# Third weight matrix: its preparation on VectorE moved from between the rotations into the first groups of attention

## The chip, the cores and the metric

The kernel runs on one core of a Trainium2 chip. The metric is the device time of one execution in microseconds (us). Five engines work side by side, each through its own list of instructions in order: PE (TensorE, matrix products and transposes), DVE (VectorE), ACT (ScalarE), POOL (GpSimd) and SP (SyncE, which issues the DMAs). They wait for each other on semaphores only. The kernel is written out engine by engine, so the order of each list is fixed by hand.

## The reference

Two layers on x of shape 2 x 512 x 512. Layer 0 is attention with rotated queries and keys, then a feed-forward block whose three weight matrices are first rounded to a table of 16 values per block of 64 weights. Layer 1 is a state-space scan and a block of low-rank experts. What matters here is the start of layer 0:

```python
q = _rope(xq, cos, sin); k = _rope(xk, cos, sin)        # 32 query heads, 8 key heads of 16
scores = einsum('bqhd,bkhd->bhqk', q, k) / sqrt(D)
probs = softmax(scores); out = einsum('bhqk,bkhd->bqhd', probs, v)
...
absmax = max(abs(flat), axis=1)                         # flat: blocks of 64 weights of w1, w2, w3
normalized = flat / where(absmax == 0, 1, absmax)
dq = NF4_CODE[searchsorted(bounds, normalized)] * absmax
h = silu(x @ dq1.T) * (x @ dq2.T); y = h @ dq3.T
```

## The kernel before

**Rotations.** The 1024 tokens are 8 tiles of 128. PE makes queries, keys and values of a tile (L1232, 16 products), DVE adds the bias and rotates (`rope(i)`: L489, L497, L498, L501, L502), ACT copies the values (L1019). PE's tile i waits until rotation i - 2 has been read. After rotation 7 and its value copy PE begins attention.

**The preparation of w3.** It works in place on the raw matrix (128 partitions x 5504 values) and has five parts in `w3_prepare`. Parts 0 and 1 take the absolute maxima of the blocks of one half each (L511). Part 2 copies the maxima, replaces zeros and takes reciprocals (L514, L516, L518, L520). Parts 3 and 4 multiply one half each by its reciprocals (L524), and each raises the semaphore `w3_v`. ACT waits for both before it compares w3 with the first edge of the table.

**Attention.** Sixteen groups (2 batches x 8 key heads), 4 token tiles t and 4 heads j in each. A loop variable n runs from -3 on every engine. In step n PE first turns the stacked queries and keys of group n + 3 (L1253; DVE copies them out of PSUM in `evac_stack`, L574). It makes score rows of group n + 2 (L1262), of which DVE takes the maximum (`row_max`, L567). It makes score columns of group n (L1280), which ACT exponentiates (`exps`, L1027), and the products with the values (L1291). DVE finishes group n - 2 (`finish`, L586 to L592) behind the first row maximum of a step, so from n = 2 on. Score rows use two PSUM banks: row product m waits for the reduction of m - 2. Column product m waits for the exponential of m - 2. POOL splits the maxima of a group (L952) when its 16 reductions are done, PE turns them (L1270), ACT copies them (L1088) and SP spreads them by DMA (L414), ahead of the columns of that group.

**Early edges, beside attention.** Three tiles of weights are already rounded during attention, 15 edges each: s = 0 to 14 belong to the first tile of w1 and w2, s = 15 to 44 to two tiles of w3. ACT makes a sign per edge (`sign`, L1044) and scales it (`signs`, L1064), POOL sums them (`sums`, L914). `signs` emits `sign(s + 1)` ahead of its own scaling of s, 0.625 edges a slot, where a slot is one (n, t): `early(slot)` = slot * 45 // 72 with slot = 4 (n + 3) + t. So `sign(15)`, the first on w3, is emitted in the slot n = 2, t = 3, between the two exponentials of that slot.

Of the kernel before, what the change touches and what calls it, by code (L numbers as in the profile page):

```python
# [24 lines left out]
TS_ = S // P  # L25
# [4 lines left out]
REP = H // KV  # L30
# [148 lines left out]
def build(nc, x, cst, wqkv, bqkv, w1, w2, w3, w_in, conv, wx, lnw, wdt, acol, w_out, base_w, base_b, lora_a, lora_b, out):  # L179
    ctx = ExitStack()  # L180
    with ctx:
# [10 lines left out]
        def bank(b, n=1, rows=P):  # L192
            return psum[0:rows, b * BANK:(b + n) * BANK]
# [247 lines left out]
        def _(dve):  # L441
# [21 lines left out]
            def normalise(k, tiles=range(NT)):  # L463

                for i in tiles:
                    if i % TS_ == 0:
                        dve.wait_ge(ln_rstd, 2 * k + i // TS_ + 1)
                    if NT * k + i >= 2:
                        dve.wait_ge(ln_tr, NT * k + i - 1)
                    V.tensor_scalar(XN[:, i % 2, :], X[:, i, :], MV[:, i, 0:1], RSTD[:, i:i + 1],  # L470
                                    ALU.subtract, ALU.mult).then_inc(ln_xn, 1)
# [12 lines left out]
            def rope(i):  # L484
                base = (i % 2) * 2 * BANK
                dve.wait_ge(qkv_done, i + 1)
                if i == 0:
                    dve.wait_ge(ld_qkv, 32)
                own.step(V.tensor_tensor(psum[:, base:base + 768], psum[:, base:base + 768], BQ, ALU.add))  # L489
                own.wait()  # L490
                ps = psum[:, base:base + QK].rearrange("p (h d) -> p h d", d=HD)
                t = i % TS_
                cos, sin = (const(n)[:, t * HD:t * HD + HD].unsqueeze(1).broadcast_to([P, QK // HD, HD])
                            for n in ("cos", "sin"))
                if i:
                    dve.wait_ge(rope_done, i)
                own.step(V.tensor_tensor(QC, ps, cos, ALU.mult))  # L497
                V.tensor_tensor(QS, ps, sin, ALU.mult).then_inc(rope_read, 1)  # L498
                dve.wait_ge(rope_read, i + 1)
                r = R[:, i, :].rearrange("p (h d) -> p h d", d=HD)  # L500
                V.tensor_tensor(r[:, :, 0:HD // 2], QC[:, :, 0:HD // 2], QS[:, :, HD // 2:HD], ALU.subtract)  # L501
                V.tensor_tensor(r[:, :, HD // 2:HD], QS[:, :, 0:HD // 2], QC[:, :, HD // 2:HD], ALU.add)\  # L502
                 .then_inc(rope_done, 1)

            def w3_prepare(part):

                blocks = W3F.rearrange("p (n k) -> p n k", k=BLK)
                if part < 2:
                    half = slice(43 * part, 43 * part + 43)
                    dve.wait_ge(ld_w3, 16)  # L510
                    own.step(V.tensor_reduce(AM3[:, 0, half], blocks[:, half], AXX, ALU.max, apply_absolute_value=True))  # L511
                elif part == 2:
                    own.wait()
                    own.step(V.tensor_copy(AMX.rearrange("p g b -> p (g b)").rearrange("p (n k) -> p n k", k=2),  # L514
                                           AM3[:, 0, :].unsqueeze(2).broadcast_to([P, 86, 2])))
                    own.step(V.tensor_scalar(AM3[:, 1, :], AM3[:, 0, :], 0.0, None, ALU.is_equal))  # L516
                    own.wait()
                    own.step(V.tensor_tensor(AM3[:, 2, :], AM3[:, 0, :], AM3[:, 1, :], ALU.add))  # L518
                    own.wait()
                    own.step(V.reciprocal(AM3[:, 3, :], AM3[:, 2, :]))  # L520
                else:
                    half = slice(43 * (part - 3), 43 * (part - 3) + 43)
                    own.wait()
                    V.tensor_tensor(blocks[:, half], blocks[:, half],  # L524
                                    AM3[:, 3, half].unsqueeze(2).broadcast_to([P, 43, BLK]), ALU.mult).then_inc(w3_v, 1)

            def prepare(h):

                n = ht_rows(h)
                am = AM[0:n, h % RING]  # L530
                raw = WR[0:n, h % RING].rearrange("p w e -> p (w e)").rearrange("p (b k) -> p b k", k=BLK)
                dve.wait_ge(ld_w12[h % RING], 32 * (h // RING + 1))
                if h >= RING:
                    dve.wait_ge(dq_done, 2 * (h - RING + 1))
                own.step(V.tensor_reduce(am[:, 0, :], raw, AXX, ALU.max, apply_absolute_value=True))
                own.wait()
                own.step(V.tensor_scalar(am[:, 1, :], am[:, 0, :], 0.0, None, ALU.is_equal))
                own.wait()
                own.step(V.tensor_tensor(am[:, 2, :], am[:, 0, :], am[:, 1, :], ALU.add))
                own.wait()  # L540
                V.reciprocal(am[:, 3, :], am[:, 2, :]).then_inc(am_done, 1)

            def first_tile():

                dve.wait_ge(am_done, 1)
                for w in range(2):
                    v = WR[:, 0, w, :].rearrange("p (b k) -> p b k", k=BLK)
                    V.tensor_tensor(v, v, AM[:, 0, 3, w * (E // BLK):(w + 1) * (E // BLK)].unsqueeze(2)
                                    .broadcast_to([P, E // BLK, BLK]), ALU.mult).then_inc(nf_v, 1)

            for i in range(NT):
                rope(i)
                if i < 2:
                    normalise(0, (TS_ + 2 + i,))
                if i == 1:
                    prepare(0)
                    first_tile()
                if i >= 3:
                    w3_prepare(i - 3)

            def row_max(g, t, j):

                if t == 0 and j == 0 and g >= 2:
                    dve.wait_ge(ms_ready, g - 1)
                n = (g * TS_ + t) * REP + j
                dve.wait_ge(max_ps, n + 1)
                V.tensor_reduce(MX[:, g % 2, t, j:j + 1], bank(n % 2), AXX, ALU.max, negate=True).then_inc(max_read, 1)  # L567

            def evac_stack(g, r):

                n = 3 * g + r
                dve.wait_ge(sk_tr, n + 1)
                w = 2 if r < 2 else 1
                V.tensor_copy(QT[0:KROWS, g % 4, 2 * r:2 * r + w, :],  # L574
                              bank(7)[0:KROWS].bitcast(BF16)[:, 0:w * S].rearrange("p (s t) -> p s t", s=w))\
                 .then_inc(qt_ev, 1)

            def finish(g):

                b, kv = g // KV, g % KV  # L580
                dve.wait_ge(et_tr, g + 1)
                o_ps = bank(7).rearrange("p (t j d) -> p t j d", t=TS_, d=32)
                if g:
                    dve.wait_ge(et_used, g)
                    dve.wait_ge(x_attn, g)
                own.step(V.reciprocal(REC, o_ps[:, :, :, HD]))  # L586
                own.wait()
                V.tensor_tensor(TMP, o_ps[:, :, :, 0:HD],
                                REC.unsqueeze(3).broadcast_to([P, TS_, REP, HD]), ALU.mult).then_inc(et_used, 1)
                dve.wait_ge(et_used, g + 1)  # L590
                xs = X[:, TS_ * b:TS_ * b + TS_, REP * HD * kv:REP * HD * kv + REP * HD]
                V.tensor_tensor(xs, xs, TMP.rearrange("p t j d -> p t (j d)"), ALU.add).then_inc(x_attn, 1)  # L592

            for n in range(-3, NG + 2):
                for t in range(TS_):
                    for j in range(REP):
                        if 0 <= n + 2 < NG:
                            row_max(n + 2, t, j)
                        if j == 0 and t and 0 <= n + 3 < NG:
                            evac_stack(n + 3, t - 1)  # L600
                        if j == 0 and t == 0 and 0 <= n - 2:
                            finish(n - 2)
                    if n == NG - 1:
                        if t == 0:
                            statistics(1, 0)
                        else:
                            prepare(t)
# [202 lines left out]
            for m in range(UNITS):  # L810
                k, n = m // NS, m % NS
# [742 lines left out]
```

## Time and profile before

| | us |
|---|---|
| median of 3 runs | 1507.42 |
| lowest and highest | 1506.09, 1508.77 |
| the profiled execution's own time | 1506.38 |
| span of its trace | 1504.6 |
| DVE busy | 1171.3 (78%) |
| PE busy | 1251.7 (83%) |
| ACT busy | 755.4 (50%) |
| POOL busy | 557.2 (37%) |

Times in the trace count from the start of the span. The rotations end at about 68 us; attention lies from there to about 352 us. The views used below are the timeline (start, duration, engine, line, operation, and in brackets how long the engine had been idle and who ended it), the stretches (busy time of each engine between two times, with the clock granted to PE as a share of its full speed), and the chain of waits, which is followed back from the last instruction of the program and printed in order of time. Where the timeline merges neighbours into one row ("x2"), the duration is that of all of them.

### The profile page before, as it was taken

The numbers are of one execution on the slowest core, as the hardware profiler recorded it, in microseconds if no ns is written. First come the engines' busy times: TensorE is split into PE (matmuls) and PEld (weight loads), VectorE is DVE, ScalarE is ACT, GpSimd is POOL, SyncE is SP. The second block draws the span as 40 slices with busy tenths as digits, with TensorE's granted clock in tenths as the row PEclk, the third lists the DMA queues.
The fourth block names the chain that finished last, engine by engine and source line by source line (L and its number), as shares of the span: only waits on it lengthen the run. The fifth ranks groups of instructions, "written<-read, shape, count | busy, mean of one in ns | idle before, by whom it ended". The sixth has DMA issues, their size and how long they took to land.

```text
span 1504.6 us, 13261 instructions
## 1 busy us (share of the span) xinstructions
PE 1251.7 (83%) x3960; PEld 514.2 (34%) x3960; DVE 1171.3 (78%) x1548; ACT 755.4 (50%) x926; POOL 557.2 (37%) x566
## 2 busy tenths in 40 slices
PE   6788888886678989887999687888788778788998
PEld 3433333322333434333444122222222222234643
DVE  7878888868999999975233799999999999923311
ACT  1248888887988789731111545445444444400100
POOL 0376666641000000000000177777777787710000
PEclk9859999998889999998999599899989989999799
DMA  6000000000000000003000000000010000020000
GB/s 244 1 1 2 1 2 2 2 2 14 15 28 21 18 0 1 0 1 127 0 0 0 0 0 0 1 0 1 0 57 0 1 0 1 0 95 0 1 28 28
DMA packets 16741, 26.21 MB, mean 17 GB/s; under 512 B 7488, under 2 KB 7744, under 8 KB 15904
## 3 DMA queue, kind: packets, MB, share of 16 engines
q1 hardware_dynamic: 16672, 25.37, 4.9%
q8 instruction: 33, 0.54, 0.2%
q14 instruction: 36, 0.29, 0.1%
HBM read 23.13 MB, written 2.10 MB: 17 GB/s over the span
## 4 chain that ended last, share of the span: by engine, by line
PE 37%; DVE 21%; issue 19%; POOL 16%; ACT 5%; DMA 1%; SPq 1%; POOLq 0%; DVEq 0%; ACTq 0%
POOL arena L998 15%; PE psum L1412 7%; DVE arena L636 4%; PE psum L1512 4%; PE psum L1458 3%; DVE arena L567 3%; DVE arena L790 3%; PE psum L1376 3%; PE psum L1262 3%; PE psum L1361 3%; PE psum L1291 2%; PE psum L1473 2%; ACT arena L1076 2%; PE psum L1280 1%; PE psum L1232 1%
## 5 line engine op out<-in xcount | busy, mean ns | idle before, releaser
L1458 PE MATMUL psum<-arena 128*128 128x512 f32 x512 | 309.9, 690 | 92.3 <-POOL arena L998 91.7
L998 POOL TENSOR_TENSOR arena<-arena 128x512 f32<-128x512 f32 x256 | 328.8, 1290 | 86.7 <-DVE arena L790 85.8
L790 DVE TENSOR_TENSOR_SCAN arena<-psum,arena 128x512 f32<-128x512 f32 x256 | 310.2, 1212 | 0.0
L1192 ACT ACTIVATE psum<-arena 128x512 f32<-128x512 f32 x256 | 176.9, 692 | 247.6 <-DVE arena L790 223.4
L1076 ACT ACTIVATE arena<-arena 128x1024 f32<-128x1024 f32 (+2 forms) x210 | 223.9, 1107 | 51.2 <-DVE arena L636 37.7
L636 DVE SCALAR_TENSOR_TENSOR arena<-arena 128x1024 f32<-128x1024 f32 (+2 forms) x182 | 207.0, 1188 | 0.0
L567 DVE TENSOR_REDUCE arena<-psum 128x1 f32<-128x512 f32 x256 | 169.8, 685 | 41.8 <-PE psum L1262 39.4
L1458 PEld LDWEIGHTS psum<-arena 128*128 128x128 f32 x512 | 94.0, 210 | 249.9 <-POOL arena L998 225.7
L1376 PE MATMUL psum<-arena 128*128 128x512 f32 (+1 forms) x352 | 164.9, 630 | 16.1 <-ACT arena L1111 16.1
L783 DVE TENSOR_TENSOR arena<-arena,psum 128x512 f32<-128x512 f32 x256 | 169.6, 663 | 4.0 <-PE psum L1451 3.7
L897 POOL TENSOR_TENSOR arena<-arena 128x4 f32<-128x4 f32 x8 | 8.9, 1114 | 423.8 <-DVE arena L460 423.8
L1027 ACT ACTIVATE arena<-psum 128x1024 f32<-128x1024 f32 x128 | 125.9, 1021 | 38.5 <-PE psum L1280 38.4
L914 POOL TENSOR_TENSOR arena<-arena 128x1024 f32<-128x1024 f32 x42 | 98.8, 2352 | 106.4 <-ACT arena L1064 106.4
L1262 PE MATMUL psum<-arena 96*128 96x512 bf16 x256 | 104.4, 415 | 14.1 <-DVE arena L567 13.5
L1412 PE MATMUL psum<-arena 128*128 128x512 f32 x256 | 111.1, 592 | 0.8 <-ACT arena L1009 0.8
L1451 PE MATMUL psum<-arena 80*128 80x512 bf16 x256 | 106.3, 417 | 1.4 <-issue 1.4
L1376 PEld LDWEIGHTS psum<-arena 128*128 128x128 f32 (+1 forms) x352 | 69.5, 200 | 108.1 <-issue 87.8
L1361 PE MATMUL psum<-arena 128*128 128x512 f32 (+1 forms) x176 | 85.9, 641 | 11.9 <-issue 8.9
L1280 PE MATMUL psum<-arena 98*128 98x512 bf16 x256 | 77.6, 385 | 16.2 <-ACT arena L1027 12.9
L977 POOL TENSOR_TENSOR arena<-arena 128x512 f32<-128x512 f32 x16 | 20.3, 1266 | 174.8 <-DVE arena L775 174.8
L1009 ACT ACTIVATE arena<-psum 128x512 f32<-128x512 f32 x32 | 19.0, 597 | 128.9 <-PE psum L1218 128.9
L738 DVE TENSOR_SCALAR arena<-psum,arena 128x1024 f32<-128x1024 f32 x8 | 10.7, 1343 | 78.2 <-PE psum L1412 78.2
(153 smaller groups left out, 1495.2 us busy)
## 6 DMA issues: line engine op xcount, KB each, us to landing
arena<-w SPq DMA_DIRECT2D x20, 256.0 KB, 3.0
arena<-w_in SPq DMA_DIRECT2D x1, 4096.0 KB, 12.9
arena<-w SPq DMA_DIRECT2D x1, 2752.0 KB, 19.0
arena<-x SPq DMA_DIRECT2D x2, 1024.0 KB, 9.3
arena<-arena SPq DMA_DIRECT2D x128, 1.0 KB, 1.7
arena<-w_out SPq DMA_DIRECT2D x1, 2048.0 KB, 9.0
arena<-lora_b SPq DMA_DIRECT2D x1, 2048.0 KB, 9.7
out<-arena SPq DMA_DIRECT2D x8, 256.0 KB, 2.0
```

The lines of the kernel that those rows point to most:

```text
L567: V.tensor_reduce(MX[:, g % 2, t, j:j + 1], bank(n % 2), AXX, ALU.max, negate=True).then_inc(max_read, 1)
L636: V.scalar_tensor_tensor(acc, mark, step, acc, ALU.mult, ALU.add).then_inc(done, 2)
L783: V.tensor_tensor(DB[m % 3], DU[:, m // NS % 2, :], bank(m % 3), ALU.mult).then_inc(dbu_done, 1)
L790: V.tensor_tensor_scan(HS[m % 4], bank(3 + m % 3), DB[m % 3], 0.0, ALU.mult, ALU.add)\
L998: G_.tensor_tensor(G[:, m % GN, :], HS[m % 4], CR[:, m % NS, b * S:b * S + S], ALU.mult).then_inc(g_done, 1)
L1076: A.activation(like(MARK[:, t % NMARK], unit), src, ACT.Sign, scale=float(SIGNS[i][0]), bias=const("edge_bias", src.shape[0])[:, i:i + 1]) ...
L1192: A.activation(bank(3 + m % 3), D[:, k % 2, :], ACT.Exp, scale=AC[:, NS * (k // NB) + n:NS * (k // NB) + n + 1])\
L1262: T.matmul(bank(n % 2), QT[0:KROWS, g % 4, j, t * P:t * P + P], QT[0:KROWS, g % 4, REP, :], start=True, stop=True).then_inc(max_ps, 1)
L1361: mm = T.matmul(bank(6 + k % 2), HT[0:n, h, i * P:i * P + P], DQ3[0:n, h, :], start=(h == lo), stop=(h == hi - 1))
L1376: mm = T.matmul(bank(2 + 2 * w + b)[0:n], DQT[:, h % 2, w, c, 0:n], XNT[:, c, b * S:b * S + S], start=(c == 0), stop=(c == EC - 1))
L1412: mm = T.matmul(bank(2 * half + b), WI[:, e, half * DI + c * P:half * DI + c * P + P], XNT[:, e, b * S:b * S + S], start=(e == 0), stop=(e ...
L1458: T.matmul(bank(6 + k % 2), ident, G[:, m % GN, :], start=(n == 0), stop=(n == NS - 1)).then_inc(ysum, 1)
```

## The change

The five calls of `w3_prepare` leave the loop of the rotations, where part i - 3 stood behind rotation i for i = 3 to 7. They go into DVE's attention loop: part n + 2 stands behind the last row maximum of group n + 2, at the end of the steps n = -2, -1, 0, 1 and 2. The instructions are the same; no other engine's list is changed.

```diff
@@ -555,8 +555,6 @@
                 if i == 1:
                     prepare(0)
                     first_tile()
-                if i >= 3:
-                    w3_prepare(i - 3)
 
             def row_max(g, t, j):
 
@@ -600,6 +598,8 @@
                             evac_stack(n + 3, t - 1)
                         if j == 0 and t == 0 and 0 <= n - 2:
                             finish(n - 2)
+                        if j == REP - 1 and t == TS_ - 1 and 0 <= n + 2 < 5:
+                            w3_prepare(n + 2)
                     if n == NG - 1:
                         if t == 0:
                             statistics(1, 0)
```

## Rows read from the trace of the kernel before

**Rows 1.** The chain of waits between 40 and 72 us: start, duration, what.
```profile
62.55 2.51 issue
...
71.47 0.61 DVE arena L574
```

**Rows 2.** The timeline of DVE and PE in the rotations: start, duration, engine, line.
```profile
46.98 0.97 DVE L489 TENSOR_TENSOR psum<-psum,arena 128x768 f32<-128x768 f32 x1 [0.37 <-PE psum L1232]
51.16 3.00 DVE L511 TENSOR_REDUCE arena<-arena 128x43 f32<-128x2752 f32 x1
57.47 0.24 DVE L514 COPY arena<-arena 128x172 f32<-128x172 f32 x1
58.15 0.69 DVE L520 RECIPROCAL arena<-arena 128x86 f32<-128x86 f32 x1
68.45 3.02 DVE L524 TENSOR_TENSOR arena<-arena 128x2752 f32<-128x2752 f32 x1
68.17 1.06 PE L1253 MATMUL psum<-arena 128*96 128x128 bf16 x8 [5.69 <-ACT arena L1019]
```

**Rows 3.** Three stretches of attention: start:end, length, busy time by engine, granted clock.
```profile
75.90:104.20 28.30, 21.78 (x77) 8.43 (x77) 23.66 (x39) 8.40 (x9) 20.74 (x30) 0.50 0.01 1
104.20:120.20 16.00, 15.30 (x82) 5.60 (x80) 12.00 (x20) 13.31 (x15) 9.68 (x16) 0.82 0.01 2
120.20:135.50 15.30, 13.70 (x92) 5.28 (x92) 11.90 (x20) 12.57 (x15) 9.66 (x16) 1.00 0.02 2
```

**Rows 4.** The timeline of DVE where step n = -2 ends.
```profile
89.10 1.29 DVE L567 TENSOR_REDUCE arena<-psum 128x1 f32<-128x512 f32 x2 [0.17 <-PE psum L1262]
...
92.02 0.69 DVE L567 TENSOR_REDUCE arena<-psum 128x1 f32<-128x512 f32 x1 [0.17 <-PE psum L1262]
```

**Rows 5.** The timeline of DVE and PE where step n = -1 ends.
```profile
103.49 1.36 DVE L567 TENSOR_REDUCE arena<-psum 128x1 f32<-128x512 f32 x2 [0.17 <-PE psum L1262]
105.98 1.06 PE L1262 MATMUL psum<-arena 96*128 96x512 bf16 x2
```

**Rows 6.** The timeline of DVE, POOL and PE where step n = 0 ends.
```profile
119.54 1.94 DVE L567 TENSOR_REDUCE arena<-psum 128x1 f32<-128x512 f32 x3 [0.63 <-PE psum L1262]
120.21 2.35 POOL L914 TENSOR_TENSOR arena<-arena 128x1024 f32<-128x1024 f32 x1 [0.16 <-ACT arena L1064]
121.62 0.38 PE L1262 MATMUL psum<-arena 96*128 96x512 bf16 x1
```

**Rows 7.** The timeline of DVE, POOL and PE where step n = 1 ends.
```profile
134.80 1.42 DVE L567 TENSOR_REDUCE arena<-psum 128x1 f32<-128x512 f32 x2 [0.41 <-PE psum L1262]
135.60 2.35 POOL L914 TENSOR_TENSOR arena<-arena 128x1024 f32<-128x1024 f32 x1 [3.35 <-ACT arena L1064]
136.87 1.36 DVE L592 TENSOR_TENSOR arena<-arena 128x256 f32<-128x256 f32 x1
138.98 0.38 PE L1262 MATMUL psum<-arena 96*128 96x512 bf16 x1 [0.60 <-DVE arena L567]
```

**Rows 8.** The timeline of DVE late in attention, where POOL is idle.
```profile
353.10 0.42 DVE L592 TENSOR_TENSOR arena<-arena 128x256 f32<-128x256 f32 x1
```

**Rows 9.** The timeline of ACT, DVE and PE where steps n = 2, 3 end.
```profile
149.56 1.16 ACT L1044 ACTIVATE arena<-arena 128x1024 f32<-128x1024 f32 x1
151.07 1.42 DVE L567 TENSOR_REDUCE arena<-psum 128x1 f32<-128x512 f32 x2 [0.63 <-PE psum L1262]
152.72 0.59 PE L1280 MATMUL psum<-arena 98*128 98x512 bf16 x2 [0.37 <-ACT arena L1027]
155.13 0.38 PE L1262 MATMUL psum<-arena 96*128 96x512 bf16 x1 [0.61 <-DVE arena L567]
167.18 1.42 DVE L567 TENSOR_REDUCE arena<-psum 128x1 f32<-128x512 f32 x2 [0.41 <-PE psum L1262]
```

**Rows 10.** Two stretches after the last tile's products, columns as in rows 3.
```profile
62.50:66.00 3.50, 0.00 (x0) 0.00 (x0) 3.50 (x2) 0.00 (x0) 0.00 (x0) 0.93 0.00 0
66.00:68.00 2.00, 0.00 (x0) 0.00 (x0) 1.93 (x4) 0.36 (x2) 0.00 (x0) 0.50 0.00 0
```

## The prediction, made before the result was known

> **What bounds the kernel now.** I read the stretches first, then the chain of waits over the rotations and the first steps of attention, then the timeline at the five places where the parts arrive. The chain says what the removal can give: behind the last tile's products (62.55) it waits 2.51 us, which is DVE in part 3, and later it runs through part 4 until the first copy of a stack at 71.47 [rows 1]. Parts 0 and 1 cost less there: after part 0 DVE still waits 0.37 us for PE [rows 2].
>
> The stretches say what the new place has to spare [rows 3]. In steps n = -2 and -1 (75.9 to 104.2) DVE is busy 23.66 of 28.3 us, PE's clock is 0.50, and the two take turns. From n = 0 on no engine is full: in step n = 1, PE works 13.70, ACT 12.57 and DVE 11.90 of 15.3 us. That looks like 3.4 us of room on DVE in each step. It isn't room for one block of 3 us: PE may run only two score rows ahead of DVE, and then stops with all that stands behind in its list, the score columns for ACT among them. The other engines' idle time is made of the same hand-overs. So I follow each part to the first PE instruction that is late.
>
> **What the removal gives.** Without part 3, rotation 7 starts when PE has done tile 7, 2.51 us earlier [rows 1]. The first turn of a stack on PE, at 68.17, goes to 65.66 and takes 1.06 [rows 2]. DVE, no longer in part 4, copies it at about 66.8 and not at 71.47: **-4.65 us**. The five parts are 13.4 us of DVE work (3.0 x 4, and 1.37 for part 2 from 57.47 to 58.84) [rows 2], so 8.8 of them were hidden behind PE's tiles and other engines.
>
> **What the five parts cost in their new place.** A block of 3.02 us is taken as 3.05 with its hand-over. Times are those of the trace of before; all that was late earlier shifts both sides alike.
>
> *Part 0, end of n = -2.* The last maximum of group 0 ends at 89.75 (the first of the two from 89.10), and the fourth of group 1 starts at 92.02 [rows 4]. With the block between, two score rows lie ready, the third is made while the second is reduced, and the fourth starts at 89.75 + 3.05 + 3 x 0.65 + 0.1 = 94.85. **+2.8 us**; only 0.25 is hidden.
>
> *Part 1, end of n = -1.* The last maximum ends at 104.18. PE's product at 105.98 waits for the reduction behind it [rows 5], which ends at 104.18 + 3.05 + 0.65 = 107.9; the next product is 0.15 later still. **+2.1 us**. The cover is PE's first score columns; ACT gets ahead by 2 us there and waits later.
>
> *Part 2, end of n = 0.* It starts at 120.2, and alone would end at 121.57; PE's product at 121.62 [rows 6] would then wait for a reduction that ends at 122.25: +0.65. But POOL's sum runs from 120.21 to 122.56 [rows 6], and part 2 has an addition with two inputs from SBUF. The nearest row is the last instruction of `finish`, of the same kind: 0.42 us where POOL is idle [rows 8], 1.36 us where it starts inside a POOL sum (135.60 to 137.95), and then it ends 0.28 after that sum [rows 7]. So I let the addition end after 122.56, and part 2 near 123.55 (about 1.0 of its 1.37 is left). The product goes to 124.25: **+2.6 us**. Both ends, 0.65 and 2.6, stay in the range.
>
> *Part 3, end of n = 1.* Here `finish` already follows behind the next maximum, and PE's product at 138.98 waits 0.60 us for the reduction behind it [rows 7]. No cover is left, so the whole block counts: **+3.05 us**.
>
> *Part 4, end of n = 2.* This one also adds a wait. ACT's first sign on w3 starts at 149.56 [rows 9] and needs both products. DVE can only start part 4 after the last maximum at 151.75 and ends it at 154.8. So the sign starts 5.3 us late, and behind it in ACT's list stand the scaling of edge 14 (which POOL's sum and the split of the maxima wait for) and the exponentials that PE's columns at 152.72 need. PE stops there 5.3 us. DVE does its `finish` meanwhile, so the 0.61 us that PE waited for it at 155.13 [rows 9] come back: **+4.65 us**.
>
> *The clock.* PE idles some 5.7 us in that stop (from its last score row, about 152.3, to 158.0). Before attention it sat idle from 62.5, and its clock fell shortly before 66 [rows 10]. I expect it to fall from 2.4 to 1.2 GHz again. Step n = 0 began with the low clock, its mean 0.82 [rows 3], so low for 5.8 us, and took 16.0 us where n = 1 took 15.3: **+0.7 us**. The bounds are 0 (it stays up) and 2.9 (half of 5.8, if PE set every microsecond).
>
> **Sum:** -4.65 + 2.8 + 2.1 + 2.6 + 3.05 + 4.65 + 0.7 = +11.25 us. On the profiled execution's 1506.38 that is 1517.6. Its time lies 1.04 under the median of the runs, 1507.42, so I predict 1518.7. Nothing later takes the delay back: no transfer or timer has a fixed date, and the rest of the program follows the end of attention. SP's and POOL's lists aren't passed by anything that moves, but both wait longer: POOL for edge 14, SP for the next maxima.
>
> **The skill's rule.** The rows show the 0.42 and 1.36 us above. The Trainium skill, "SBUF — State Buffer", section "SBUF: two separate sides", says that a VectorE instruction with two SBUF inputs and a GpSimd instruction share a pair of ports, and that the one that starts first holds it to its end. By this part 3 too could lose: a POOL sum starts at 135.60, 0.1 us after part 3 would [rows 7]. I take this as a rival below.
>
> **The rivals.**
>
> *POOL first.* If POOL's sum starts ahead of part 3, the block starts only at 137.95: +2.35. `finish` then runs free, 0.42 instead of 1.36 [rows 7, 8]: -0.94. That gives +1.4, so 1520.1. Against it stands that DVE would be ready 0.1 us earlier. Chance 0.15.
>
> *The clock stays up.* PE's idle time ahead of attention shrinks from 5.6 to about 3 us, and the clock fell some 3 us into the old one [rows 10]. If it stays at 2.4 GHz, the turns in n = -2 and -1 get shorter. At most DVE becomes the bound, 28.3 - 23.66 = 4.6 us [rows 3]; I take 3, and the loss of 0.7 at the later stop vanishes too: about 1515. For it: PE is back at work at about the time at which the clock fell in the old gap. Against: its work between the turns is thin. Chance 0.15.
>
> *Half hidden.* `finish` is DVE work of 2.1 us (136.2 to 138.2) that begins with n = 2. Step n = 1, without it, took 15.3 us; step n = 3 took 16.1 (151.75 to 167.86) [rows 7, 9]. Only 0.8 of 2.1 showed. If the parts hide in the same ratio, 13.4 x 0.38 = 5.1 us stand against -4.65, and ACT's stop at part 4 is swallowed: 1507.9, no change. Against it: `finish` has used that cover up before part 3 comes, and parts 0 and 1 lie where DVE has none. Chance 0.09.
>
> *All hidden (the other side).* If DVE's idle 3.4 us in a step can really be gathered into one block, because ACT works off what it has in hand while DVE is away, every part is free and the 4.65 us remain: 1502.8. It decides from the point where PE and ACT have 3 us of work that needs no new maximum. The two banks hold 1.3 us of reductions, and ACT's sign needs part 4 itself. Chance 0.06.
>
> **How the numbers follow.** The forecast has 0.55. Together with "POOL first" and "clock stays up" that is 0.85 for slower, less 0.01 for a clock effect so large that it cancels. A measurement of this kernel tells 0.2%, 3 us, from no change: faster 0.07, same 0.09, slower 0.84. The low end of the range is all low bounds together (part 2 at 0.65, the clock up at its full 4.6 and no loss at the stop): 1518.7 - 1.95 - 4.6 - 0.7 = 1511.4, and a little under it for a partial cover, 1510. The high end is the clock at 2.9 and POOL first: 1518.7 + 2.2 + 1.4 = 1522.3, so 1523.
>
> **What would show it.** Right: DVE's first copy of a stack near 66.8; no DVE block between the rotations, and waits for PE before each; the split of group 0's maxima 4.7 us earlier, that of group 2's roughly where it was; the chain of waits through L511 and L524 in attention; ACT idle some 5 us before the sixteenth sign, with DVE's L524 as the releaser, and PE idle behind it; the rest of the trace shifted by about 11 us. Wrong: steps n = -2 to 2 as long as before, or a sign on w3 that starts without a wait. A shift of the whole in the scan or the experts would mean that something else moved.

## The result, and the profile after

| | before | after |
|---|---|---|
| median of 4 runs each, us | 1506.76 | 1525.02 |
| lowest and highest, us | 1503.20, 1508.77 | 1520.54, 1525.35 |
| the profiled execution's own time, us | 1506.38 | 1525.25 |
| span of its trace, us | 1504.6 | 1523.5 |
| PE busy, us | 1251.7 | 1262.0 |
| DVE busy, us | 1171.3 | 1173.0 |

The ratio of the changed kernel to the one before is 1.0117, with a 95% interval of 1.009 to 1.0144: 17.6 us slower (by the medians 18.3, by the two traces 18.9). The forecast was 1518.7, slower by 11.25, with 1523 as the upper end. In the new code `row_max` is L565 (was L567), `evac_stack` L572 (L574), and `finish` L584 to L590 (L586 to L592). L511 to L524 and the lines of the other engines keep their numbers.

The timeline of the changed kernel at the end of the rotations and at parts 0 and 1 (start, duration, engine, line, operation, idle time before and who ended it):

```profile
62.40 0.97 DVE L489 TENSOR_TENSOR psum<-psum,arena 128x768 f32<-128x768 f32 x1 [1.68 <-PE psum L1232]
...
65.52 0.62 PE L1253 MATMUL psum<-arena 128*96 128x128 bf16 x8 [3.16 <-ACT arena L1019]
66.17 0.69 DVE L572 COPY arena<-psum 96x1024 bf16<-96x1024 bf16 x1 [0.29 <-PE psum L1253]
...
70.49 1.29 DVE L565 TENSOR_REDUCE arena<-psum 128x1 f32<-128x512 f32 x2 [0.70 <-PE psum L1262]
...
84.25 3.01 DVE L511 TENSOR_REDUCE arena<-arena 128x43 f32<-128x2752 f32 x1
...
88.00 1.18 PE L1262 MATMUL psum<-arena 96*128 96x512 bf16 x2 [2.94 <-DVE arena L565]
...
101.30 3.01 DVE L511 TENSOR_REDUCE arena<-arena 128x43 f32<-128x2752 f32 x1
...
105.05 1.18 PE L1262 MATMUL psum<-arena 96*128 96x512 bf16 x2 [1.67 <-DVE arena L565]
```

DVE now waits for PE ahead of rotation 7 (1.68 us). PE turns the first stack at 65.52 and not at 68.17 [rows 2], and takes 0.62 us for it and not 1.06, because its clock has not yet fallen. The first copy of a stack starts at 66.17, before at 71.39 (the timeline; the chain of waits in [rows 1] has it at 71.47). Parts 0 and 1 stand where the diff puts them, and behind each PE stops, for 2.94 and 1.67 us.

The same view at parts 2, 3 and 4:

```profile
120.54 2.39 POOL L914 TENSOR_TENSOR arena<-arena 128x1024 f32<-128x1024 f32 x1 [0.16 <-ACT arena L1064]
120.63 2.35 DVE L516 TENSOR_SCALAR arena<-arena 128x86 f32<-128x86 f32 x1
...
124.69 0.38 PE L1262 MATMUL psum<-arena 96*128 96x512 bf16 x1 [2.58 <-DVE arena L565]
...
124.99 1.68 PE L1291 MATMUL psum<-arena 128*32 128x512 f32 x8
...
140.10 3.02 DVE L524 TENSOR_TENSOR arena<-arena 128x2752 f32<-128x2752 f32 x1
...
140.29 5.04 POOL L914 TENSOR_TENSOR arena<-arena 128x1024 f32<-128x1024 f32 x1 [3.34 <-ACT arena L1064]
...
143.86 0.38 PE L1262 MATMUL psum<-arena 96*128 96x512 bf16 x1 [2.00 <-DVE arena L565]
...
146.37 0.58 PE L1262 MATMUL psum<-arena 96*128 96x512 bf16 x1 [1.14 <-DVE arena L565]
...
161.38 3.02 DVE L524 TENSOR_TENSOR arena<-arena 128x2752 f32<-128x2752 f32 x1
...
164.43 1.15 ACT L1044 ACTIVATE arena<-arena 128x1024 f32<-128x1024 f32 x1 [5.05 <-DVE arena L524]
...
167.58 1.01 PE L1280 MATMUL psum<-arena 98*128 98x512 bf16 x2 [5.54 <-ACT arena L1027]
```

Each block ends in a stop of PE: 2.58 us behind part 2, 2.00 and 1.14 behind part 3, and 5.54 behind part 4, where ACT waits 5.05 us for L524 before the sixteenth sign. In part 2 the compare with zero (L516) takes 2.35 us: it started 0.09 us after a POOL sum and ends with it. Part 3 started 0.19 us ahead of POOL's sum, and that sum then takes 5.04 us.

The row that the forecast does not explain is L1291 at 124.99. These eight products take 1.68 us. Before, at the same place, they took 1.07, and the clock stood at 1.00 (PE's timeline, then a stretch):

```profile
121.92 1.07 PE L1291 MATMUL psum<-arena 128*32 128x512 f32 x8
```

```profile
110.00:150.00 40.00, 35.38 (x235) 12.91 (x237) 32.29 (x53) 33.95 (x39) 26.45 (x40) 1.00 0.02 2
```

The stretches of the changed kernel show why (start:end, length, busy time of PE, PEld, DVE, ACT, POOL, granted clock, DMA share, GB/s):

```profile
110.00:112.00 2.00, 2.00 (x11) 0.31 (x9) 0.69 (x1) 1.49 (x2) 0.00 (x0) 0.58 0.00 0
...
122.00:124.00 2.00, 0.11 (x1) 0.00 (x0) 1.93 (x4) 1.20 (x2) 1.84 (x5) 1.00 0.00 0
124.00:126.00 2.00, 1.31 (x9) 0.25 (x9) 1.79 (x3) 0.00 (x0) 1.86 (x3) 0.83 0.00 0
126.00:128.00 2.00, 2.00 (x14) 1.18 (x11) 0.69 (x1) 0.60 (x1) 0.02 (x1) 0.50 0.00 0
128.00:130.00 2.00, 1.80 (x8) 0.54 (x7) 1.47 (x3) 0.80 (x1) 0.00 (x0) 0.82 0.00 0
...
146.00:152.00 6.00, 5.63 (x24) 2.35 (x28) 4.01 (x7) 2.09 (x3) 5.68 (x8) 0.50 0.01 3
152.00:154.00 2.00, 2.00 (x19) 0.79 (x12) 0.78 (x2) 0.42 (x1) 0.00 (x0) 0.84 0.02 1
166.00:168.00 2.00, 0.42 (x2) 0.17 (x3) 0.68 (x2) 2.00 (x3) 1.40 (x1) 0.57 0.00 0
168.00:172.00 4.00, 4.00 (x20) 1.27 (x19) 1.23 (x2) 1.97 (x3) 3.70 (x8) 0.50 0.02 4
172.00:174.00 2.00, 2.00 (x9) 0.72 (x7) 1.41 (x4) 0.51 (x1) 1.94 (x8) 0.72 0.00 0
```

PE's clock falls from 2.4 to 1.2 GHz (1.00 to 0.50) behind parts 2, 3 and 4. In these stretches of 0.50 PE is the engine that is busy nearly all the time. Before, the clock stood at 1.00 from 110 to 354 us, the whole rest of attention.

**Where the time went.** I set the same instruction of both traces side by side. The delay is its start after, less its start before, and the step is what the delay has grown by since the row above.

| checkpoint | before | after | delay | step | what lies between |
|---|---|---|---|---|---|
| first row maximum | 75.94 | 70.49 | -5.45 | -5.45 | the removal |
| first maximum of group 1's second tile | 93.30 | 90.50 | -2.80 | +2.65 | part 0 |
| first maximum of group 2's second tile | 108.36 | 107.56 | -0.80 | +2.00 | part 1 |
| last maximum ahead of part 2 | 119.54 | 119.87 | +0.33 | +1.13 | clock rises later |
| row product behind part 2 | 121.62 | 124.69 | +3.07 | +2.74 | part 2 |
| copy of the turned maxima, L1088 | 127.41 | 132.10 | +4.69 | +1.62 | low clock behind part 2 |
| row product behind part 3 | 138.98 | 146.37 | +7.39 | +2.70 | part 3 |
| last maximum ahead of part 4 | 151.07 | 160.77 | +9.70 | +2.31 | low clock behind part 3 |
| column product behind part 4 | 152.72 | 167.58 | +14.86 | +5.16 | part 4 |
| next copy, L1088 | 159.79 | 176.40 | +16.61 | +1.75 | low clock behind part 4 |
| last split of maxima, L952 | 330.79 | 347.48 | +16.69 | +0.08 | steady attention |
| first statistics, L455 | 344.16 | 362.19 | +18.03 | +1.34 | low clock in the tail |
| end of the span | 1504.6 | 1523.5 | +18.9 | +0.9 | all the rest |

The removal and the five blocks come to -5.45 + 2.65 + 2.00 + 2.74 + 2.70 + 5.16 = +9.80. The stretches of low clock come to 1.13 + 1.62 + 2.31 + 1.75 + 1.34 = +8.15.

### The profile page after: what moved, and what is told of

Same layout as the page of the kernel before. It is cut to its first block, busy times and chain, and to the rows that moved or that the text cites. A ratio compares the mean times of both kernels' runs of the same rounds, so it can differ in the third digit from the quotient of the medians.

```text
span 1523.5 us, 13261 instructions
## 1 busy us (share of the span) xinstructions
PE 1262.0 (83%) x3960; PEld 517.3 (34%) x3960; DVE 1173.0 (77%) x1548; ACT 756.2 (50%) x926; POOL 558.5 (37%) x566
## 4 chain that ended last, share of the span: by engine, by line
PE 38%; DVE 20%; issue 19%; POOL 16%; ACT 5%; DMA 1%; SPq 1%; POOLq 0%; DVEq 0%; ACTq 0%
POOL arena L998 15%; PE psum L1412 7%; DVE arena L636 4%; PE psum L1512 4%; PE psum L1458 4%; DVE arena L565 3%; PE psum L1262 3%; PE psum L1232 3%; DVE arena L790 3%; PE psum L1291 3%; PE psum L1361 2%; PE psum L1376 2%; PE psum L1473 2%; PE psum L1280 2%; ACT arena L1076 2%
## 5 line engine op out<-in xcount | busy, mean ns | idle before, releaser
L565 DVE TENSOR_REDUCE arena<-psum 128x1 f32<-128x512 f32 x256 | 169.9, 685 | 49.9 <-PE psum L1262 47.6
L1291 PE MATMUL psum<-arena 128*32 128x512 f32 x512 | 71.8, 633 | 0.1
```

## Experiments

Theory A: each block stops PE for most of its length, and a fall of PE's clock behind such a stop costs more, 1.6 to 2.3 us in the ledger. Rival B: the low clock is a bystander, and the late products would be late at the full clock too. Rival C: the path pays for DVE's work wherever and in whatever portions it is done. In E1 to E3, E7 and E8, parts 0 to 2 stand again where they were, behind rotations 3 to 5; E4, E5 and E6 start from the changed kernel.

**E1, the two products alone.** Parts 3 and 4 stay at the ends of n = 1 and n = 2.

```diff
-                if i >= 3:
+                if 3 <= i < 6:
                     w3_prepare(i - 3)
...
+                        if j == REP - 1 and t == TS_ - 1 and n in (1, 2):
+                            w3_prepare(n + 2)
```

> Parts 0, 1 and 2 stand between the rotations again; parts 3 and 4 stay at the ends of n = 1 and 2 as in the change. Theory A (each block stops PE, and each stop of 2 us or more also lowers PE's clock for some 6 us): the start still gains 5.4 us, because the three early parts lie beside PE's tiles; part 3 costs 2.7 and its clock 2.3, part 4 with ACT's wait and its clock 6.9: 6.5 us over the kernel before, about 1513. Rival B (a stop costs its block and the wait, the low clock is a bystander): 2.7 + 4.65 - 5.4 = +1.9, about 1508.5. Rival C (the path pays each microsecond of DVE work, wherever it stands): 6.0 - 5.4 = +0.6, about 1507.

Measured: 1513.18 us beside 1506.63, ratio 1.004 (1.0025 to 1.0054). The ledger's steps for these two parts and their clock, less the removal, are 2.70 + 2.31 + 5.16 + 1.75 - 5.45 = +6.47; measured are +6.55, with an interval of 3.8 to 8.1. So near a match is in part luck: E1's trace also has a fall in the tail that the sum leaves out. PE in E1's timeline:

```profile
133.66 0.38 PE L1264 MATMUL psum<-arena 96*128 96x512 bf16 x1 [2.00 <-DVE arena L567]
...
157.11 1.01 PE L1282 MATMUL psum<-arena 98*128 98x512 bf16 x2 [5.54 <-ACT arena L1029]
```

The two stops are those of the changed kernel to the hundredth, and behind them the clock is at 0.50 again. The last copy of a stack ahead of the first row product starts at 69.32, in the changed kernel at 69.36: the whole saving of the removal came from parts 3 and 4, and parts 0 to 2 cost nothing where they were.

**E2, the two products where the clock is low anyway.** As E1, but at the ends of n = -2 and -1, in place of parts 0 and 1.

```diff
+                        if j == REP - 1 and t == TS_ - 1 and n in (-2, -1):
+                            w3_prepare(n + 5)
```

> Parts 0, 1 and 2 between the rotations; parts 3 and 4 at the ends of n = -2 and -1, where PE's clock is low anyway and ACT's sign is far away. Theory A: -5.4 + 2.7 + 2.0, and 1.1 for a later rise of the clock in n = 0: +0.4 us, no change, about 1507; no further fall of the clock in n = 0 to 3. Rival B: -0.7, no change either, but without the later rise. If the wait of ACT's sign is not what made part 4 dear, the second block should cost as much as in the change, and the time be about 1512.

Measured: 1507.44 us, ratio 1.0005 (0.9996 to 1.0013): no difference. From 110 to 176 us the granted clock is 1.00 in every stretch. By the ledger two blocks here cost 2.65 + 2.00 = 4.65 and the removal gives 5.45. The same two instructions that cost 12 us in E1 (5.45 and the 6.55) cost about 6 here (5.45 and the 0.8 between the medians), and 4.9 in E2's trace up to the end of step n = 0: there is no wait of ACT, and the clock is low already. The expectation's later rise was hardly there: the clock rose at about 109.9, and step n = 0 lost 0.2 us to it.

**E3, the two products in eight pieces.** Each follows the second row maximum of a token tile in steps n = 0 and 1. Six of them take 0.8 to 0.9 us; two are held up beside POOL, to 1.26 and 1.77.

```diff
+            def w3_piece(q):
+                cut = slice(86 * q // 8, 86 * (q + 1) // 8)
...
+                V.tensor_tensor(blocks[:, cut], blocks[:, cut], ...).then_inc(w3_v, 1)
...
-                act.wait_ge(w3_v, 2)
+                act.wait_ge(w3_v, 8)
...
+                        if j == 1 and n in (0, 1):
+                            w3_piece(TS_ * n + t)
```

> Parts 0, 1 and 2 between the rotations; the two products cut into eight pieces of 0.75 us, one behind the second row maximum of each token tile of n = 0 and 1. Same work on DVE in the same steps, no block longer than its gaps. Theory A: a piece fits into DVE's gaps of about 0.6 us, PE never stops 2 us, the clock doesn't fall: -5.4 + 8 x 0.2 = -3.8 us, about 1503. Rival C (the path pays each microsecond of DVE work): -5.4 + 6.3 = +0.9, about 1508. If POOL's sums hold the pieces up, each can cost up to 2 us more: 1510 or more.

Measured: 1503.99 us, ratio 0.9979 (0.997 to 0.9989), faster than both kernels. Two of E3's eight pieces on DVE's timeline, and two of its stretches:

```profile
105.07 0.88 DVE L533 TENSOR_TENSOR arena<-arena 128x704 f32<-128x704 f32 x1
...
116.95 1.77 DVE L533 TENSOR_TENSOR arena<-arena 128x640 f32<-128x640 f32 x1
```

```profile
110.00:116.00 6.00, 4.58 (x29) 1.62 (x25) 5.97 (x10) 6.00 (x7) 4.48 (x7) 1.00 0.02 3
116.00:122.00 6.00, 5.01 (x37) 1.93 (x39) 6.00 (x9) 4.31 (x6) 5.42 (x7) 1.00 0.01 1
```

DVE does the same 6 us of products in the same two steps, is busy all of the time in those stretches, and the clock stays at 1.00. C fails here: the amount of work is that of E1, and the time is 9.2 us less. No stop of PE in steps n = 0 and 1 reaches 0.8 us.

**E4, part 4 two slots sooner,** behind tile t = 1 of n = 2 in the changed kernel, so that it is done when ACT comes to the sign.

```diff
-                        if j == REP - 1 and t == TS_ - 1 and 0 <= n + 2 < 5:
+                        if j == REP - 1 and t == TS_ - 1 and 0 <= n + 2 < 4:
                             w3_prepare(n + 2)
+                        if j == REP - 1 and t == 1 and n == 2:
+                            w3_prepare(4)
```

> The change with part 4 moved ahead by two token tiles: behind the last row maximum of t = 1 of n = 2, so that ACT's sixteenth sign, in t = 3, finds it done. Theory A: ACT's wait of 5 us is gone, a stop of about 3 us for the block comes in its place, and whether the clock falls there decides the rest: 1.7 us less than the change with a fall, 4 less without: 1521 to 1523. If the wait of ACT was free because DVE stops PE as long anyway: no difference to the change, 1525.

Measured: 1519.94 us, ratio 1.009 (1.0075 to 1.0104); that is 5.1 us under the changed kernel, more than expected. PE on E4's timeline, behind part 4:

```profile
158.92 0.38 PE L1264 MATMUL psum<-arena 96*128 96x512 bf16 x1 [2.66 <-DVE arena L565]
```

The block still stops PE, now for 2.66 us in place of 5.54: ACT's wait had doubled the stop. The clock falls behind it too, as the stretch around it shows (granted clock 0.72):

```profile
158.00:164.00 6.00, 5.08 (x25) 1.79 (x29) 4.99 (x10) 3.31 (x4) 3.52 (x6) 0.72 0.00 0
```

It was at 0.50 from about 160.6 to 164.0, half as long as in the changed kernel (166.3 to 173.1), and this fall left nothing: the delay against the kernel before was 13.7 us behind the block and 13.7 again at the end of the step. In all, part 4 and its clock cost 2.8 us here and 6.9 in the changed kernel: 4.1 of the 5.1 us. A further 1.3 is the fall in the tail (below): E4's clock falls there only at 355.2, where it costs nothing up to the first statistics. Against it stand 1.25 us at the start, where E4's clock fell before the first turn of a stack (at 65.0 us; in the changed kernel at 67.3). The rest stays open.

**E5, PE kept busy behind part 2.** The changed kernel with twelve more products ahead of the late row; they go to an unused PSUM bank and nothing reads them.

```diff
+                        if n == 1 and t == 0 and j == 2:
+                            bank7_free()
+                            for _ in range(12):
+                                T.matmul(bank(7), ...)
                         if 0 <= n + 2 < NG:
                             score_rows(n + 2, t, j)
```

> The change, with twelve products of 512 columns that nobody reads, put into PE's list at n = 1, t = 0, ahead of the score row that waits for part 2: PE works through its stop of 2.6 us. Nothing else changes; the stop itself stays. Theory A (the low clock behind a stop has a price of its own): PE's clock stays at 2.4 GHz behind part 2, the 1.6 us between the score row and the copy of the maxima of that step are won back, the falls behind parts 3 and 4 remain: 1523.4. Rival B (the low clock is a bystander): 1525 as the change.

Measured: 1523.81 us, ratio 1.0103 (1.0084 to 1.0122). As a time this settles nothing: runs of either kernel lie further apart than the 1.6 us in question. The trace does settle it. PE and ACT on E5's timeline, and the stretch that was at 0.50 in the changed kernel:

```profile
123.24 2.75 PE L1312 MATMUL psum<-arena 96*128 96x512 bf16 x12
...
125.98 0.38 PE L1262 MATMUL psum<-arena 96*128 96x512 bf16 x1
...
126.29 1.07 PE L1291 MATMUL psum<-arena 128*32 128x512 f32 x8
...
131.78 0.57 ACT L1088 ACTIVATE arena<-psum 8x512 bf16<-8x512 bf16 x1
```

```profile
126.00:128.00 2.00, 2.00 (x19) 0.83 (x20) 1.37 (x3) 0.58 (x1) 1.24 (x2) 1.00 0.00 0
```

DVE's block is as long as before (L516 is held for 2.36 us), but PE does not stop, and its clock stays at 2.4 GHz. From the late row product to the copy of the maxima there pass 131.78 - 125.98 = 5.80 us, in the changed kernel 132.10 - 124.69 = 7.41, in the kernel before 127.41 - 121.62 = 5.79. The difference, 1.61, is the ledger's 1.62. B fails: here the low clock has a price of its own. The same was not tried behind parts 3 and 4, where all PSUM banks hold something that is still to be read.

**E6, part 2 away from POOL.** The changed kernel with part 2 behind tile t = 1 of n = 0, where POOL has no sum.

```diff
-                        if j == REP - 1 and t == TS_ - 1 and 0 <= n + 2 < 5:
+                        if j == REP - 1 and t == TS_ - 1 and n in (-2, -1, 1, 2):
                             w3_prepare(n + 2)
+                        if j == REP - 1 and t == 1 and n == 0:
+                            w3_prepare(2)
```

> The change, with part 2 moved two token tiles ahead, behind the last row maximum of t = 1 of n = 0, where POOL had no sum to work on. Theory A (part 2 is dear because POOL's sum holds it for 2.2 us, and the longer stop drops the clock): part 2 lasts 1.4 us, costs 0.5 to 1.4, and the clock doesn't fall behind it: 3 to 4 us less than the change, 1521 to 1522. If POOL is not the cause: part 2 lasts as long as in the change, 1525.

Measured: 1519.81 us, ratio 1.0082 (1.0066 to 1.0098), 5.2 under the changed kernel. The compare on E6's timeline, and two stretches:

```profile
113.98 0.20 DVE L516 TENSOR_SCALAR arena<-arena 128x86 f32<-128x86 f32 x1
```

```profile
112.00:114.00 2.00, 2.00 (x14) 1.19 (x11) 0.79 (x3) 0.00 (x0) 0.00 (x0) 0.50 0.03 2
...
124.00:130.00 6.00, 5.01 (x40) 1.83 (x33) 4.43 (x7) 4.96 (x7) 3.76 (x8) 1.00 0.00 0
```

The compare takes 0.20 us in place of 2.35, PE doesn't stop, and the clock is at 1.00 where it had fallen in the changed kernel. But E6's clock rose only at about 114.7, so part 2 ran while it was still low and PE was busy nearly all the time: E6 shows what POOL's hold costs the compare, not what a short part 2 would do at the full clock. The copy of the maxima comes at 129.19, in the changed kernel at 132.10: 2.9 us of the 5.2. By the first statistics (358.06 for 362.19) it is 4.1, as E6's profile lacks the fall in the tail (below), which is 1.2; the rest stays open.

**E7 and E8, the size of the pieces.** E3 with four pieces (behind t = 1 and 3) and with sixteen (behind the second and the fourth maximum of a tile).

```diff
-                cut = slice(86 * q // 8, 86 * (q + 1) // 8)
+                cut = slice(86 * q // 4, 86 * (q + 1) // 4)      # E8: 16
...
-                act.wait_ge(w3_v, 8)
+                act.wait_ge(w3_v, 4)                             # E8: 16
...
-                        if j == 1 and n in (0, 1):
-                            w3_piece(TS_ * n + t)
+                        if j == 1 and t % 2 == 1 and n in (0, 1):   # E8: j % 2 == 1
+                            w3_piece(2 * n + t // 2)                # E8: 2 * (TS_ * n + t) + j // 2
```

> As with the eight pieces, but four pieces of 1.5 us, in the second and fourth token tile of n = 0 and 1. Theory A: each piece is longer than DVE's gap of 0.6 by 0.9, PE stops about 1 us, the clock stays: -5.4 + 3.6 = -1.8 us, about 1505. Rival C (the path pays each microsecond of DVE work): +0.7, about 1507.5. If stops of 1 us drop the clock too: 4 x 1.5 more, about 1511.

> As with the eight pieces, but sixteen of 0.4 us, behind the second and the fourth row maximum of each token tile of n = 0 and 1. Theory A (what counts is how far a block outlasts DVE's gap): they fit, and only fixed parts of the instruction and POOL's holds are paid: -5.4 + 1.5 = -3.9 us at best, 1503 to 1504, no worse than eight pieces. Rival C: 16 x 0.45 = 7.2 us of work, +1.8: about 1508.5.

Measured: E7 1503.87 us, ratio 0.998 (0.997 to 0.999); E8 1505.54, ratio 0.9991 (0.9981 to 1.0001). E7 is a little under A's 1505. Sixteen pieces were to be no worse than eight; E8's median is 1.6 us above E3's and 1.7 above E7's, and its interval reaches 1. The intervals overlap, so worse is likely and not certain. DVE and PE, first of E7, then of E8, and a stretch of E8:

```profile
112.38 2.60 DVE L533 TENSOR_TENSOR arena<-arena 128x1408 f32<-128x1408 f32 x1
...
115.73 0.38 PE L1273 MATMUL psum<-arena 96*128 96x512 bf16 x1 [1.48 <-DVE arena L576]
```

```profile
111.25 2.32 DVE L533 TENSOR_TENSOR arena<-arena 128x384 f32<-128x384 f32 x1
...
114.31 0.59 PE L1273 MATMUL psum<-arena 96*128 96x512 bf16 x1 [1.93 <-DVE arena L576]
```

```profile
114.00:116.00 2.00, 1.69 (x9) 0.31 (x9) 2.00 (x5) 1.75 (x2) 1.74 (x4) 0.50 0.00 0
```

A piece of E8 that takes 0.55 us elsewhere met a POOL sum and took 2.32. Five of its sixteen pieces took longer than their like, by 4.0 us in all; in E3 two of eight, by 1.3, and in E7 two of four, by 1.5. Behind the one shown PE stood for 1.93 us, and the clock was at 0.50 from 114 to 120; E7's stop of 1.48 was followed by 1.00. So E8 shows a fall without any long block. What that fall cost can't be told from the stop and from POOL's holds in this trace. A had named these holds, but not how many there would be. Its figure of 2 us for a stop that lowers the clock doesn't hold either.

## Why the prediction was wrong

**The sign and the mechanism held.** The removal gives less than the blocks cost, each block stops PE because it may run only two score rows ahead, and the block with ACT's wait, part 4, is the dearest.

**The step that failed is the clock term**: "*The clock* ... I expect it to fall from 2.4 to 1.2 GHz again", once, behind part 4, for 0.7 us, with 2.9 as the upper bound. The clock fell behind parts 2, 3 and 4, and these falls cost 1.62, 2.31 and 1.75. Each is inside the bound that I had set for one, but I had set it for one only. The stops behind parts 2 and 3 were in my own sum, at nearly their right lengths, and I did not ask of them what I asked of the stop behind part 4. The price of 0.7 was taken from the whole of step n = 0; the ledger shows two to three times as much per fall. The missing 7.6 us of the trace (18.9 where 11.25 stood) are these falls (5.68 for 0.7), 2.5 us of other clock (next paragraph) and 0.95 of the rest, less 0.75 by which the other terms were too high. Of the three prices, that behind part 2 is confirmed by E5. For the other two there is no run without the fall; but the delay grows by about as much behind part 3 in two more traces with a fall of the same length, 6.8 us (E1 2.0, E5 2.2), and by 3.5 in E6, where the fall lasted 10.2 us. A price is not the same for every fall: E4's behind part 4 left nothing.

**Another 2.5 us are clock, too, of another kind.** In step n = 0 the clock rose at about 111.7 (0.58 in the stretch from 110 to 112), before at about 109.9: +1.13. In E5, which does the same work up to there, it rose at about 114.5 and step n = 0 lost another 1.29 us. So how late it rises differs between executions; but that it rises later goes with the blocks. Set back by the delay that each trace has just ahead of it, the rise stands at 107.7 to 110.2 in the five traces without blocks at the ends of n = -2 and -1 (before, E1, E3, E7, E8), and at 110.4 to 115.4 in the five with them (E2, the changed kernel, E4, E5, E6). With one trace of each kernel this is argued and not shown. In the tail of attention the clock fell behind a stop that the kernel before has as well. PE there, first before, then after:

```profile
333.28 0.59 PE L1280 MATMUL psum<-arena 98*128 98x512 bf16 x2 [1.68 <-ACT arena L1027]
...
334.02 1.02 PE L1291 MATMUL psum<-arena 128*32 128x512 f32 x5
```

```profile
349.95 0.59 PE L1280 MATMUL psum<-arena 98*128 98x512 bf16 x2 [1.68 <-ACT arena L1027]
...
350.79 1.92 PE L1291 MATMUL psum<-arena 128*32 128x512 f32 x5
```

The stop is 1.68 us in both; behind it the same products run at the full clock in the one and at half of it in the other. The profiles of E1, E2, E3 and E5 have a fall at this stop as well, those of E4, E6, E7 and E8 have none, and kernels of about the time of the one before are found on either side (E2 and E3, E7 and E8). These 1.34 us I count as what one execution can differ from another; no run here settles it. The Trainium skill, "TensorE: Matmul & The Clock Gate", part 1 (the HAM clock gate), says that the warm-up varies from run to run of the same kernel, and the rise at 111.7 and 114.5 agrees. It also puts the cost of that warm-up at under 1% of a typical kernel's span. The 8.15 us here are 0.5% of 1523.5, but most of them are falls in the middle of the kernel, and they are nearly half of what this change cost.

**The other terms, one by one.** The removal: -5.45 where -4.65 stood. I had the first turn at 1.06 us, the low clock; with a stop of 3.16 in place of 5.69 us the clock was still up, and it took 0.62. (In E4 the clock had fallen by then, and the removal gave 4.2.) Part 0 +2.65 (2.8), part 1 +2.00 (2.1), part 3 +2.70 (3.05), part 4 +5.16 (4.65). In all +9.80 without the clock, where I had 10.55.

Part 2 cost +2.74 (2.6), but by another instruction than I named. I let the addition with two SBUF inputs (L518) be held; the compare with one (L516) was held instead, and L518 then took 0.25. The rule that I had cited, of the Trainium skill, "SBUF — State Buffer", section "SBUF: two separate sides", counts a VectorE instruction in a two-port mode besides one with two SBUF inputs. The trace agrees with the lock held for a whole instruction: L516 ends with POOL's sum, E6 has it at 0.20 us alone, and the sum that meets part 3 takes 5.04 us. Which of the two conditions L516 fulfilled no run here shows. So DVE and POOL hold each other up here with no semaphore between them, other than the account of the engines ahead of the prediction has it.

**The rivals.** "POOL first" did not come: DVE was first by 0.19 us, as the forecast had it. "The clock stays up" failed: it fell some 2 us into attention and stayed at 0.50 until about 111.7. "All hidden" failed at every block, and "half hidden" too: at most a third of a block was hidden (part 1, 2.00 of 3.01). Of pieces more is hidden: the same two products, 6 us of work, cost 1.7 us in E3's trace and 0.9 in E7's, behind a removal that gave 5.2 and 5.3.

## What to carry to other kernels

Spare time of an engine inside a pipelined loop can be used in small portions, not as one block as long as the sum: the same two products made the kernel 0.4% slower as two blocks of 3 us and 0.2% faster in eight pieces of 0.8 us or four of 1.5. When a change adds stops to PE, ask of each one whether the clock falls behind it, and charge each fall separately, from a stretch of the same work at both clocks. Before splitting finer, count how often a piece will meet an instruction of the engine that it is held up by.

## What the runs showed that I had not expected

- A VectorE compare with one input from SBUF, 86 values per partition, takes 0.20 us alone and 2.35 when it starts 0.09 us after a GpSimd sum. It ended within 0.1 us of the sum. A product of 0.55 us took 2.32 when it started 0.45 us after such a sum (E8).
- It works the other way round too: GpSimd's sum of 1024 values takes 2.35 us alone and 5.04 when it starts 0.19 us after a VectorE product of 3.02.
- TensorE's clock fell behind stops of 2.58 (E5 without the stop: no fall), 2.66 (E4), 1.93 (E8) and, in the tail, 1.68 us, and did not behind 1.48 (E7) and, in the tail of the kernel before, 1.68. Behind part 3 it was still up after the stop of 2.00 and fell in the next one, of 1.14. The three falls behind blocks in the changed kernel cost 1.6 to 2.3 us; one of half the length, in E4, left nothing.
- The clock's rise differs between executions of the same instructions: at about 111.7 us in the changed kernel and 114.5 in E5, worth 1.29 us.
